# The first phase of an eight-layer graph network as one straight program: front of one graph against back of another

## The chip, the core and the metric

The kernel runs on one core of a Trainium2 chip. Such a core has TensorE (PE, matrix products into PSUM), VectorE (DVE), ScalarE (ACT), GpSimd (POOL) and SyncE (SP, which here only issues DMAs). Each takes its instructions in program order from a queue of its own, and they wait for each other on semaphores. The metric is device time of one execution in microseconds (us); less is better.

## The reference, cut to what matters

x is 16 graphs of 512 nodes with 128 channels, adj is 16 matrices of 512 by 512. Eight layers follow, each added to its input:

```python
x = x + gat(layernorm(x), adj)          # graph attention, softmax over neighbours
x = x + mamba2(layernorm(x))            # short convolution, chunked scan, gate, output product
x = x + gcn(layernorm(x), adj)          # adj @ (x @ W) + b
x = x + top1_experts(layernorm(x))      # 32 small experts, one chosen per node
x = x + gru(layernorm(x), adj)          # 17-tap convolution, distances, messages, gates
x = x + attention_moe(layernorm(x))     # causal attention, then 2 of 8 experts per node
x = x + root_gnn(layernorm(x), adj)
x = x + moe2(layernorm(x))              # 2 of 16 experts per node
```

The graphs do not depend on each other, except that a node sent to an expert gets its row after all rows that earlier graphs sent there (a running count, `place`).

## The kernel before

Everything is float32. There are seven phases: the first phase (the first five layers, then attention and the choice of two experts, with the rows scattered to `moe_in` in memory), a table of expert tiles, the experts, a second phase, and the same three again. The change is in the first phase.

A loop `nc.Fori(0, B // U)` (L1955) runs 8 turns of U = 2 graphs. Each graph of a turn has a lane u = 0 or 1 with buffers of its own: `x`, `xh` (normalised x), `xT`, `adjT`, `work` (15 slots of 128x512) and half of PSUM, `PS[u]` with four banks of 128x512. In a turn every engine runs gat, mamba, gcn, top1, gru, attn in this order (L1975 and after), and in a stage the same step first for lane 0, then for lane 1 (`for u in range(U)`), so both graphs are always in the same stage. The order is written by hand; nothing schedules it. Two places are finer than whole steps: gat's VectorE loop runs two tiles ahead, and attention's row blocks t of both lanes are pipelined (`BLOCKS`).

Every layer starts alike: VectorE takes mean and variance of x (L442, L445, L447), GpSimd raises to the power -1/2 (L458), VectorE normalises (L435), TensorE transposes (L465), ScalarE copies out (L474).

The steps that the prediction names: gat: GpSimd adds the mask (L596). mamba: projection (L614, L616), four-tap convolution on VectorE (L753, L759) and for the B and C channels on ScalarE and GpSimd (L714, L889), tanh (L718, L720), products after the decays (L671, L678), z (L685). gcn: product with `adjT` (L931). top1: eight expert groups (L991, L992), output product (L999). gru: three passes of 17 taps (L1061), distances (L1071), messages (L1077), nine gate products (L1086 to L1088), the gates on ScalarE and VectorE (L1127 to L1165). attn: scores (L1387), maximum (L1468), exponents (L1435), transposes that carry the softmax divisor (L1397), values (L1405), routing.

A turn ends with a barrier of all engines and a clearing of the semaphores (`clear`, L1956, L1931). SyncE loads the transposed adjacency in a turn when gat is done with the plain one, and the next turn's adjacency and x when gru and attention are done with theirs.

Of the kernel before, what the change touches and what calls it, by code (L numbers as in the profile page):

```python
# [15 lines left out]

# [12 lines left out]
P = 128  # L29
# [62 lines left out]
def build_network(nc, d, out):  # L92
# [6 lines left out]
    with ExitStack() as ctx:  # L99
# [396 lines left out]
        def by_graph(u, it):  # L496

            return T * u + it + 1

        def gat_tensor(pe):  # L500
            turn_tensor(pe, 0, lambda u: xh[u], lambda u: pe.wait_ge(S["normed"], nth(0, u)), None)
            for u in range(U):
                pe.wait_ge(S["chan"], nth(0, u))
                nc.tensor.matmul(PS[u][:, 3, :], gat_wdst[:], xT[u][:], start=True, stop=True)
                for t in range(T):
                    mm = nc.tensor.matmul(PS[u][:, 2, t:t + 1], xT[u][:, cols(t)], gat_wa[:, 0:1], start=True, stop=True)
                mm.then_inc(S["gat_halves"], 1)
                for t in range(T):
                    mm = nc.tensor.matmul(PS[u][:, 1, cols(t)], xT[u][:, cols(t)], gat_w[:], start=True, stop=True)
                mm.then_inc(S["gat_products"], 1)  # L510
            for u in range(U):
                for it in range(T):

                    pe.wait_ge(S["gat_p"], by_graph(u, it))
                    if it == 0:
                        pe.wait_ge(S["gat_h"], nth(0, u))
                    if it == 1:
                        pe.wait_ge(S["gat_src"], nth(0, u))
                    if it >= 2:
                        pe.wait_ge(S[f"gat_pT{u}"], it - 1)  # L520
                    for jt in range(T):
                        mm = nc.tensor.transpose(PS[u][:, 1 + it % 2, cols(jt)], work[u][:, it, cols(jt)], ident[:])
                    mm.then_inc(S["gat_p_turned"], 1)
                for it in range(T):
                    pe.wait_ge(S[f"gat_pT{u}"], it + 1)
                    for jt in range(T):
                        mm = nc.tensor.matmul(PS[u][:, 0, cols(it)], work[u][:, 4 + it, cols(jt)],
                                              work[u][:, 8, cols(jt)], start=(jt == 0), stop=(jt == T - 1))
                mm.then_inc(S["gat_out"], 1)

        def gat_scalar(act):
            turn_scalar(act, 0, lambda u: xT[u][:])
            for u in range(U):
                act.wait_ge(S["gat_src"], nth(0, u))
                for it in range(T):
                    nc.scalar.activation(work[u][:, it, :], PS[u][:, 3, :], ACT.Identity,
                                         bias=sm[u][:, 0, it:it + 1]).then_inc(S["gat_sum"], 1)
                act.wait_ge(S["gat_products"], nth(0, u))
                nc.scalar.activation(work[u][:, 8, :], PS[u][:, 1, :], ACT.Copy).then_inc(S["gat_h"], 1)
            for u in range(U):  # L540
                for it in range(T):
                    act.wait_ge(S["gat_max"], by_graph(u, it))
                    nc.scalar.activation(work[u][:, it, :], work[u][:, it, :], ACT.Exp,
                                         bias=sm[u][:, 1, it:it + 1], accum_out=sm[u][:, 2, it:it + 1])\
                        .then_inc(S["gat_p"], 1)
            for it in range(T):
                act.wait_ge(S["gat_p_turned"], by_graph(1, it))
                nc.scalar.activation(work[1][:, 4 + it, :], PS[1][:, 1 + it % 2, :], ACT.Copy).then_inc(S["gat_pT1"], 1)

        def gat_vector(dve, ch):  # L550
            norm_vector(dve, ch, 0, x, xh, lambda u: None, True)
            for u in range(U):
                nc.vector.tensor_scalar(adjT[u][:], adjT[u][:], 0.0, NEG, ALU.is_le, ALU.mult).then_inc(S["gat_penalty"], 1)
                dve.wait_ge(S["gat_halves"], nth(0, u))
                nc.vector.tensor_copy(sm[u][:, 0, 0:T], PS[u][:, 2, 0:T]).then_inc(S["gat_src"], 1)

            tiles = [(u, it) for u in range(U) for it in range(T)]

            def leaky(u, it):
                e = work[u][:, it, :]  # L560
                dve.wait_ge(S["gat_sum"], by_graph(u, it))
# [3 lines left out]
            leaky(*tiles[0])  # L565
            leaky(*tiles[1])
            for u in range(U):
                for it in range(T):
                    e = work[u][:, it, :]
                    if T * u + it + 2 < len(tiles):  # L570
                        leaky(*tiles[T * u + it + 2])
                    dve.wait_ge(S["gat_masked"], by_graph(u, it))
                    nc.vector.tensor_reduce(sm[u][:, 1, it:it + 1], e, AX.X, ALU.max, negate=True).then_inc(S["gat_max"], 1)
                    if u == 1:
                        dve.wait_ge(S["gat_p_turned"], by_graph(0, it))
                        nc.vector.tensor_copy(work[0][:, 4 + it, :], PS[0][:, 1 + it % 2, :]).then_inc(S["gat_pT0"], 1)

            def update(u):
                dve.wait_ge(S["gat_p"], by_graph(u, T - 1))
                ch.link(nc.vector.reciprocal(den[u][:], sm[u][:, 2, 0:T]))  # L580
                dve.wait_ge(S["gat_out"], nth(0, u))
                for t in range(T):
                    ins = nc.vector.scalar_tensor_tensor(out=x[u][:, t, :], in0=PS[u][:, 0, cols(t)],
                                                         scalar=den[u][:, t:t + 1], in1=x[u][:, t, :],
                                                         op0=ALU.mult, op1=ALU.add)
                ins.then_inc(S["x"], 1)
            return update

        def gat_gpsimd(pool, ch):
            rstd_gpsimd(pool, 0)  # L590
            for u in range(U):
                pool.wait_ge(S["gat_penalty"], nth(0, u))
                for it in range(T):
                    e = work[u][:, it, :]
                    pool.wait_ge(S["gat_leaky"], by_graph(u, it))
                    nc.gpsimd.tensor_tensor(e, e, adjT[u][:, it, :], ALU.add).then_inc(S["gat_masked"], 1)  # L596

        def state(u, c):

            return work[u][0:DST, (5, 8)[c // 2], 256 * (c % 2):256 * (c % 2 + 1)]
# [1566 lines left out]
```

## Time and profile before

| | us |
|---|---|
| median of 3 runs (lowest, highest) | 4614.73 (4603.96, 4616.57) |
| the profiled execution's own time | 4601.55 |
| its span, first to last instruction | 4599.5 |
| of it the first phase, first load to last barrier | 2942.9 |
| busy: PE, DVE, POOL, ACT | 2915.5, 2143.7, 1328.6, 1222.6 |

The page of the profile is one execution. Its part 2 cuts the span into 40 slices of 115 us; the first phase is slices 1 to 26. The chain that ended last is only followed back through the last phase there, so for the first phase one reads windows and the order of time instead.
### The profile page before, as it was taken

Reading aid. Unit: us, or ns where it says so; the run is one execution under the profiler, and the core shown is the slowest. Engines: PE = TensorE matmul, PEld = TensorE weight load, DVE = VectorE, ACT = ScalarE, POOL = GpSimd, SP = SyncE. Lnnn points to the kernel's source line nnn. Section 1 sums busy time; section 2 is a strip of 40 time slices with the busy share of each in tenths; the row PEclk is TensorE's granted clock in tenths of the full one; section 3 lists DMA queues with packets and bytes.
Section 4 is the critical chain, followed back from the end, with each engine's and each line's share of the span. In section 5 each row is a group of like instructions: output and inputs, shape, how many; then the busy total and the mean of one; then the engine's idle time right before and its main releaser. Section 6 shows DMA issues by size and latency. Waiting matters only on the chain. (4 is left out here: it accounts for less than half of the span.)

```text
span 4599.5 us, 50069 instructions
## 1 busy us (share of the span) xinstructions
PE 2915.5 (63%) x15606; PEld 2030.3 (44%) x15607; DVE 2143.7 (47%) x6483; ACT 1222.6 (27%) x3075; POOL 1328.6 (29%) x1352
## 2 busy tenths in 40 slices
PE   3786785796687587588678679658873323298200
PEld 2455554554454454455555455436552222166100
DVE  5535625724734743643562572444334555443343
ACT  2223223323323323422322332324330000044100
POOL 3312312312321231331231231220016666600455
PEclk9797797697698688779769769779996656599655
DMA  3000000000000000000000000011112233322235
GB/s 120 10 19 29 5 24 10 19 28 10 19 10 19 28 10 19 28 10 19 29 5 23 10 19 28 10 47 43 45 44 92 95 97 98 83 74 76 60 89 66
DMA packets 205854, 179.89 MB, mean 39 GB/s; under 512 B 25569, under 2 KB 168620, under 8 KB 205004
## 3 DMA queue, kind: packets, MB, share of 16 engines
q1 hardware_dynamic: 145549, 118.35, 8.1%
q0 software_dynamic: 19776, 40.54, 4.0%
q10 hardware_dynamic: 40320, 18.37, 1.4%
q8 instruction: 112, 1.84, 0.2%
q14 instruction: 97, 0.79, 0.1%
HBM read 121.47 MB, written 55.71 MB: 39 GB/s over the span
## 5 line engine op out<-in xcount | busy, mean ns | idle before, releaser
L458 POOL TENSOR_TENSOR rstd<-var,minus_half 128x4 f32<-128x4 f32 x160 | 163.5, 1023 | 1347.0 <-DVE var L447 1346.6
L1281 POOL DMA_INDIRECT work<-moe_out,rows x224 | 217.1, 969 | 753.9 <-DVEq L1287 687.8
L1254 POOL DMA_INDIRECT moe_in<-sent,sent_to x288 | 285.1, 990 | 160.5 <-issue 128.4
L1801 PE MATMUL PS<-experts,work 128*128 x832 | 290.3, 460 | 0.1
L465 PE MATMUL PS<-ident,work 128*128 128x128 f32 x128 | 27.4, 353 | 344.4 <-DVE work L1558 266.2
L1819 PE MATMUL PS<-experts,work 128*128 (+1 forms) x1392 | 211.0, 282 | 0.3
L474 ACT ACTIVATE xT<-PS 128x512 f32<-128x512 f32 x80 | 47.8, 597 | 578.9 <-PE PS L465 578.9
L1397 PE MATMUL PS<-work 128*128 128x128 f32 x1280 | 184.7, 306 | 23.3 <-POOL work L1508 23.3
L1397 PEld LDWEIGHTS PS<-work 128*128 128x128 f32 x1280 | 172.5, 217 | 28.3 <-POOL work L1508 28.3
L1819 PEld LDWEIGHTS PS<-experts,work 128*128 128x128 f32 (+1 forms) x1392 | 177.3, 192 | 3.9 <-issue 1.0
L465 PEld LDWEIGHTS PS<-ident,work 128*128 128x128 f32 x128 | 19.5, 179 | 356.9 <-DVE work L1558 267.0
L1435 ACT ACTIVATE work<-PS,sm 128x128 f32<-128x128 f32 (+3 forms) x256 | 132.4, 526 | 162.5 <-DVE sm L1469 162.5
L435 DVE TENSOR_SCALAR xh<-x,mv,rstd 128x128 f32<-128x128 f32 x448 | 127.3, 361 | 95.5 <-POOL rstd L458 94.3
L1878 DVE SCALAR_TENSOR_TENSOR work<-work,PS 128x341 f32<-128x341 f32 x136 | 69.5, 511 | 213.8 <-ACT work L1870 213.8
L1801 PEld LDWEIGHTS PS<-experts,work 128*128 128x128 f32 x832 | 142.9, 199 | 43.1 <-issue 8.7
L1508 POOL TENSOR_TENSOR work<-ident,sm 128x256 f32<-128x256 f32 x128 | 76.0, 612 | 297.0 <-DVE sm L1482 296.3
L1794 PE MATMUL PS<-ident,work 128*128 128x128 f32 x192 | 58.3, 304 | 159.2 <-DMA work<-moe_in 157.3
L465 PE MATMUL PS<-ident,xh 128*128 128x128 f32 x256 | 55.8, 357 | 142.6 <-DVE xh L435 141.6
L1468 DVE TENSOR_REDUCE sm<-PS 128x2 f32<-128x256 f32 (+3 forms) x128 | 104.9, 819 | 88.3 <-PE PS L1389 88.3
L1810 PE MATMUL PS<-ident,work 128*128 128x128 f32 (+1 forms) x696 | 129.5, 284 | 21.6 <-DVE work L1863 11.4
L442 DVE BATCH_NORM_STATS2 stats<-x 128x6 f32<-128x128 f32 x512 | 111.6, 281 | 48.2 <-issue 33.1
L1145 DVE TENSOR_TENSOR work<-work,adjT 128x512 f32<-128x512 f32 x64 | 44.3, 692 | 188.1 <-ACT work L1118 188.1
(407 smaller groups left out, 7510.1 us busy)
## 6 DMA issues: line engine op xcount, KB each, us to landing
adjT<-in_adj_t_dram SPq DMA_DIRECT2D x32, 1024.0 KB, 8.4
adjT<-in_adj_dram SPq DMA_DIRECT2D x18, 1024.0 KB, 6.4
work<-moe_in SPq DMA_DIRECT2D x192, 64.0 KB, 1.9
moe_out<-work ACTq DMA_DIRECT2D x192, 64.0 KB, 1.5
carry_x<-x SPq DMA_DIRECT2D x32, 256.0 KB, 2.3
x<-carry_x SPq DMA_DIRECT2D x24, 256.0 KB, 4.2
adjT<-moe_in SPq DMA_DIRECT2D x88, 64.0 KB, 1.9
moe_out<-adjT ACTq DMA_DIRECT2D x88, 64.0 KB, 1.5
```

Source lines behind the costliest of these rows:

```text
L435: ins = nc.vector.tensor_scalar(dst[u][:, t, :], src[u][:, t, :], mv[u][:, t, 0:1], rstd[u][:, t:t + 1], ALU.subtract, ALU.mult)
L442: n = ch.mark(nc.vector.bn_stats(stats[u][:, t, :], src[u][:, t, :]))
L458: nc.gpsimd.tensor_tensor(rstd[u][:], var[u][:], minus_half[:], ALU.pow).then_inc(S["rstd"], 1)
L465: mm = nc.tensor.transpose(PS[u][:, 0, cols(t)], src(u)[:, t, :], ident[:])
L1254: nc.gpsimd.indirect_dma_start(out=moe_in, out_offset=bass.IndirectOffsetOnAxis(ap=sent_to[u][:, t, k:k + 1], axis=0), in_=sent[u][:, t, : ...
L1281: nc.gpsimd.indirect_dma_start(out=work[u][:, 9 + 2 * s + k, cols(t)], out_offset=None, in_=moe_out[0:P * TILES(n)], in_offset=bass.Indire ...
L1397: mm = nc.tensor.matmul(PS[u][:, h, cols(s)], work[u][:, 7 + h, cols(s)], shares(u)[:, h, :], start=True, stop=True)
L1435: ins = nc.scalar.activation(work[u][:, 7 + h, 0:w], PS[u][:, h, 0:w], ACT.Exp, scale=HDA ** -0.5, bias=sm[u][:, 1 + t, h:h + 1], accum_ou ...
L1468: ch.link(nc.vector.tensor_reduce(sm[u][:, 5, pair], PS[u][:, pair, 0:w], AX.X, ALU.max))
L1801: mm = nc.tensor.matmul(PS[j % 2][:, 1 + b, 0:hidden], work[j % 2][:, 3, cols((j // 2) % 2)], w(expert[j]), start=True, stop=True)
L1810: mm = nc.tensor.transpose(PS[j % 2][0:w, 3, cols(f)], work[j % 2][:, 8 + (j // 2) % 2, P * f:P * f + w], ident[:])
L1819: mm = nc.tensor.matmul(PS[j % 2][:, 3, 3 * P:4 * P], work[j % 2][0:w, 10 + (j // 2) % 2, cols(f)], down(expert[j], f, w), start=(f == 0 a ...
```

## The change

The loop is gone. The program of the first phase is written out for all 16 graphs, in 17 halves (`two_graphs`, L2079). In half h, graph h runs the front (gat, mamba, gcn, top1; 33 steps) in lane h mod 2, and graph h-1 runs the back (gru, attn with routing; 32 steps) in the other lane. Half 0 has no back, half 16 no front. Each layer's function is now a generator for one graph, with a `yield` after each step, on every engine alike, so that step k means the same on all four. Each engine's queue is the steps F0 B0 F1 B1 ... F31 B31 F32 in strict alternation. Steps F0 to F7 are gat, F8 to F20 mamba, F21 to F23 gcn, F24 to F32 top1; B0 to B8 are gru, B9 to B31 attention and routing (its four row blocks are B15 to B26, three steps each).

```diff
-            with nc.Fori(0, B // U) as turn:
-                    def _(pe):
-                        gat_tensor(pe)
-                        mamba_tensor(pe)
-                        gcn_tensor(pe)
-                        top1_tensor(pe)
-                        gru_tensor(pe)
-                        attn_tensor(pe)
...
+        FRONT_STEPS, BACK_STEPS = 8 + 13 + 3 + 9, 9 + 23
+        def two_graphs(engine, ch, name):
+            ahead = sorted([((k + 0.5) / FRONT_STEPS, 0) for k in range(FRONT_STEPS)]
+                           + [((k + 0.5) / BACK_STEPS, 1) for k in range(BACK_STEPS)])
+            for half in range(B + 1):
+                front = chain.from_iterable(FRONT[name](engine, ch, half) if half < B else ())
+                back = chain.from_iterable(BACK[name](engine, ch, half - 1) if half > 0 else ())
+                for _, which in ahead:
+                    next((front, back)[which], None)
```

The work of a graph stays the same. Within it: gat's four transposed tiles go through three PSUM banks and are copied out by VectorE (tiles 0, 2) and ScalarE (1, 3); before, one lane's were all VectorE's and the other's all ScalarE's. gru's distances stand between the tap passes instead of behind all six. Attention's row blocks follow one another for one graph. The sixteen indirect DMAs of the scatter (L1254), which GpSimd issued in a row under top1, are now issued two at a time in F12 to F15. SyncE's loads and stores are the same ones, graph by graph (`x_in`, `adj_in`, `adjT_in`, `stored` count up). Semaphores are no longer cleared between graphs, so each wait has a count that grows with the graph (`at`, `of_lane`). The second phase changes only in the names of two semaphores.

TensorE at gru in the loop; PS0 and PS1 are the two lanes:

```order
L1061 MATMUL PS0<-g_high0,g_c2_high 128x512 x17
L1061 MATMUL PS0<-g_high0,g_c2_low 128x512 x17
L1061 MATMUL PS0<-g_low0,g_c2_high 128x512 x17
L1061 MATMUL PS1<-g_high1,g_c2_high 128x512 x17
L1061 MATMUL PS1<-g_high1,g_c2_low 128x512 x17
L1061 MATMUL PS1<-g_low1,g_c2_high 128x512 x17
```

and the same engine in half 1, where PS1 is graph 1 in gat and PS0 is graph 0 in gru:

```order
L1138 MATMUL PS0<-g_high0,g_c2_high 128x512 x17
L1147 MATMUL PS0<-work0 128x512 x2
L1138 MATMUL PS0<-g_high0,g_c2_low 128x512 x17
L1147 MATMUL PS0<-work0 128x512 x2
L574 MATMUL PS1<-ident,work1 128x128 x16
L1138 MATMUL PS0<-g_low0,g_c2_high 128x512 x17
L1153 MATMUL PS0<-work0 128x512 x4
L583 MATMUL PS1<-work1 128x128 x16
```

Gat's transposes (L574) and output products (L583) now stand between gru's passes, distances (L1147) and messages (L1153).

VectorE at gru's gates in the loop, one lane's chain behind the other's:

```order
L1154 SCALAR_TENSOR_TENSOR work0<-work0 128x512
L1156 TENSOR_TENSOR work0<-work0,PS0 128x512
L1154 SCALAR_TENSOR_TENSOR work1<-work1 128x512
L1156 TENSOR_TENSOR work1<-work1,PS1 128x512
L1161 TENSOR_TENSOR work0<-xT0,work0 128x512
L1163 SCALAR_TENSOR_TENSOR work0<-work0 128x512
```

and in half 1 (x1 is the front's graph, x0 the back's):

```order
L647 SCALAR_TENSOR_TENSOR x1<-PS1,den1,x1 128x128 x4
L1239 SCALAR_TENSOR_TENSOR work0<-work0 128x512
L1241 TENSOR_TENSOR work0<-work0,PS0 128x512
L1244 TENSOR_TENSOR work0<-xT0,work0 128x512
L1246 SCALAR_TENSOR_TENSOR work0<-work0 128x512
L1248 SCALAR_TENSOR_TENSOR work0<-work0 128x512
L512 BN_STATS stats1<-x1 128x6 x4
L515 BN_AGGR mv1<-stats1 128x2 x4
```

The front's statistics for mamba (L512 on x1) stand behind the five gate steps of the back's graph, which wait for its nine gate products.

TensorE at mamba's middle in the loop, the two lanes' products back to back:

```order
L671 MATMUL PS0<-work0 128x64 x16
L678 MATMUL PS0<-work0 128x256 x4
L671 MATMUL PS1<-work1 128x64 x16
L678 MATMUL PS1<-work1 128x256 x4
L685 MATMUL PS0<-m_in,xT0 128x256 x4
```

and in half 1:

```order
L1464 MATMUL PS0<-work0 128x128 x4
L736 MATMUL PS1<-work1 128x64 x16
L742 MATMUL PS1<-work1 128x256 x4
L1473 MATMUL PS0<-work0 32x128 x4
L748 MATMUL PS1<-m_in,xT1 128x256 x4
L1455 MATMUL PS0<-work0 128x256 x4
```

Between mamba's products of one graph (L736, L742, L748) stand attention's small ones of the other (L1464, L1473, L1455).

## Rows read from the trace of the kernel before

**Rows 1.** Page of the profile: head, parts 1, 2, 3.

```profile
span 4599.5 us, 50069 instructions
...
PE 2915.5 (63%) x15606; PEld 2030.3 (44%) x15607; DVE 2143.7 (47%) x6483; ACT 1222.6 (27%) x3075; POOL 1328.6 (29%) x1352
...
PE   3786785796687587588678679658873323298200
...
PEclk9797797697698688779769769779996656599655
...
q8 instruction: 112, 1.84, 0.2%
```

**Rows 2.** SyncE: first load of the first phase, and the barrier ending each turn.

```profile
49.33 0.42 SPq L1951 DMA_DIRECT2D x<-in_x_dram  x1
...
L1956 SPq EVENT_SEMAPHORE  x8: 17/17/17, 416.5 to 2992.2; - x8
```

**Rows 3.** Windows: one turn of the loop, then its seven stages.

```profile
core 0: us, PE busy (x) PEld busy (x) DVE busy (x) ACT busy (x) POOL busy (x), PEclk, DMA share, GB/s
...
790.00:1157.00 367.00, 271.50 (x1416) 187.31 (x1416) 177.48 (x486) 113.44 (x254) 91.02 (x92) 0.78 0.05 18
...
779.00:823.00 44.00, 21.23 (x137) 17.62 (x138) 29.97 (x94) 15.86 (x33) 15.40 (x11) 0.65 0.15 49
823.00:911.00 88.00, 64.20 (x287) 49.34 (x286) 63.11 (x114) 30.70 (x54) 28.54 (x24) 0.63 0.00 0
911.00:928.00 17.00, 12.10 (x46) 6.59 (x44) 8.23 (x41) 1.19 (x2) 2.69 (x3) 0.90 0.00 0
928.00:982.00 54.00, 48.58 (x216) 29.36 (x217) 13.85 (x66) 11.93 (x18) 17.81 (x19) 0.87 0.05 20
982.00:1055.00 73.00, 64.31 (x228) 39.11 (x227) 20.20 (x44) 22.54 (x36) 3.36 (x9) 0.96 0.08 29
1055.00:1136.00 81.00, 54.89 (x472) 39.97 (x472) 38.17 (x101) 29.10 (x105) 20.88 (x26) 0.81 0.00 1
1136.00:1156.00 20.00, 6.72 (x52) 5.75 (x52) 9.50 (x70) 2.39 (x8) 2.58 (x3) 0.53 0.19 54
```

**Rows 4.** Windows of 10 us in that turn, columns as in Rows 3.

```profile
880.00:890.00 10.00, 10.00 (x39) 8.68 (x38) 3.67 (x3) 0.00 (x0) 4.26 (x6) 0.50 0.01 2
...
1010.00:1020.00 10.00, 10.00 (x37) 6.74 (x36) 1.75 (x3) 1.93 (x4) 0.00 (x0) 1.00 0.00 0
```

**Rows 5.** VectorE, order of time: start, length, line, operation, idle before.

```profile
793.26 1.22 DVE L553 TENSOR_SCALAR adjT<-adjT 128x2048 f32<-128x2048 f32 x1
...
973.57 0.69 DVE L1027 SCALAR_TENSOR_TENSOR x<-PS,x 128x512 f32<-128x512 f32 x1 [26.78 <-PE PS L999]
974.30 0.87 DVE L442 BATCH_NORM_STATS2 stats<-x 128x6 f32<-128x128 f32 x4
...
976.95 1.11 DVE L435 TENSOR_SCALAR xh<-x,mv,rstd 128x128 f32<-128x128 f32 x4 [1.16 <-POOL rstd L458]
```

**Rows 6.** GpSimd, order of time.

```profile
841.04 3.61 POOL L889 TENSOR_TENSOR work<-work 128x509 f32<-128x509 f32 x3 [1.86 <-ACT work L714]
...
975.88 1.04 POOL L458 TENSOR_TENSOR rstd<-var,minus_half 128x4 f32<-128x4 f32 x1 [23.00 <-DVE var L447]
```

**Rows 7.** ScalarE after gru's gates, and VectorE's last step there.

```profile
1046.44 0.69 ACT L1127 ACTIVATE work<-PS,g_half 128x512 f32<-128x512 f32 x1 [5.88 <-PE PS L1088]
...
1052.56 0.69 DVE L1165 SCALAR_TENSOR_TENSOR work<-work 128x512 f32<-128x512 f32 x1
```

**Rows 8.** TensorE: mamba's projection, then the products after its decays.

```profile
834.21 0.95 PE L616 MATMUL PS<-m_in,xT 128*128 128x4 f32 x8
...
875.37 7.09 PE L671 MATMUL PS<-work 128*128 128x64 f32 x32
882.39 3.78 PE L678 MATMUL PS<-work 64*128 64x256 f32 x8
```

**Rows 9.** ScalarE: the tanh of mamba's convolution.

```profile
845.22 1.04 ACT L720 ACTIVATE work<-work 128x1024 f32<-128x1024 f32 x1
```

More of the change, by code:

```diff
@@ L15 @@
 from contextlib import ExitStack
+from itertools import chain
 import concourse.bass as bass
@@ L550, in gat_vector, with at @@
[L550 to L559, printed above, removed]
+        def at(g, k=0, per=1):
+            return per * g + k + 1
@@ new lines, in build_network, with of_lane, stats_vector @@
+        NORMS = ("gat", "mamba", "gcn", "top1", "gru", "attn")
+        TURNS = ("gat", "mamba", "top1", "gru", "attn", "e2")
+        SUMS = ("gat", "mamba", "gcn", "top1", "gru")
+        def of_lane(g, stages, stage):
+            return len(stages) * (g // U) + stages.index(stage) + 1
+        def stats_vector(dve, ch, stage, g):
+            u = g % U
+            for t in range(T):
+                n = ch.mark(nc.vector.bn_stats(stats[u][:, t, :], x[u][:, t, :]))
+            ch.wait(n)
+            for t in range(T):
+                n = ch.mark(nc.vector.bn_aggr(mv[u][:, t, :], stats[u][:, t, :]))
+            ch.wait(n)
+            nc.vector.tensor_scalar(var[u][:], mv[u][:, :, 1], LN_EPS, None, ALU.add).then_inc(S[f"var{u}"], 1)
@@ new lines, in turn, with turned_out @@
+        def turn(pe, stage, g, src):
+            for t in range(T):
+                mm = nc.tensor.transpose(PS[g % U][:, 0, cols(t)], src[:, t, :], ident[:])
+            mm.then_inc(S[f"turned{g % U}"], 1)
+        def turned_out(act, stage, g, dst, scale=None):
+            act.wait_ge(S[f"turned{g % U}"], of_lane(g, TURNS, stage))
+            if scale is None:
+                ins = nc.scalar.activation(dst, PS[g % U][:, 0, :], ACT.Copy)
+            else:
+                ins = nc.scalar.activation(dst, PS[g % U][:, 0, :], ACT.Copy, scale=scale)
+            ins.then_inc(S[f"chan{g % U}"], 1)
@@ L578, in update @@
[L578 to L586, printed above, removed]
@@ new lines, in top1_scalar @@
+        def top1_scalar(act, g):
+            u = g % U
+            yield
+            turned_out(act, "top1", g, xT[u][:])
+            yield
+            yield
+            yield
+            for q in range(G1):
+                act.wait_ge(S["e1_up"], at(g, q, G1))
+                nc.scalar.activation(work[u][:, q, :], PS[u][:, 3 * (q % 2), :], ACT.Relu, bias=e1_b1[:, q:q + 1])\
+                    .then_inc(S["e1_hidden"], 1)
+                if q % 2:
+                    yield
+            yield
@@ L1168, in update @@
[L1168 to L1182 removed]
+                yield
```

1761 lines of the change are left out of this document (958 added, 803 removed).

## The prediction, made before the changed kernel was timed

> **What bounds the kernel now.** I read the page first. TensorE is the busiest engine, 2915.5 us of 4599.5, and the slices show it at 5 to 8 tenths through the first phase, with a granted clock between 0.6 and 0.9 [rows 1]. So no engine is full, and the order of the work counts. Next I took the borders of the phase: it runs from the first load at 49.33 to the last barrier at 2992.2, 2942.9 us, and eight barriers from 416.5 on make a turn (2992.2 - 416.5) / 7 = 368.0 us, 184 for each graph [rows 2]. Third came one turn in windows [rows 3]. PE is busy 271.5 of its 367 us, DVE 177.5, ACT 113.4, POOL 91.0. For one graph that is 136 us of PE work and 48 us in which PE waits. The reader should see in the seven stages where these waits lie: in gat and mamba (21.2 busy of 44, 64.2 of 88) and at both ends of attention, but not in top1 (48.6 of 54) or in gru up to its gates (64.3 of 73). The clock follows: 0.65 and 0.63 in gat and mamba, 0.96 in gru.
>
> The change can only act on the 48 us. Its floor for a half is PE's 136 us. Its ceiling is the two parts one after the other (251, below).
>
> **The sum.** After the change the phase is 15 halves of a length H, a half 0 with a front alone and a half 16 with a back alone. All work per graph is kept, so only the waits have to be found. I walked through one half with the order of each queue, from the moment the top1 output of the half before leaves PE, and put down where PE has nothing it may run.
>
> Wait 1, the start. VectorE must add x (0.69), take the front's statistics and the back's (974.30 to 975.88, 1.5 each with the way to GpSimd), scale the adjacency (1.22) and normalise (1.11) before the first transpose [rows 5, 6]: 0.7 + 3.0 + 1.2 + 1.1 = 6.0. Here it costs 6.0; then PE has work up to the gates, about 38 us with gaps of no more than a few tenths, since gat's chains run beside gru's taps. That is the gain of the change: in the loop the gat stage has 44 - 21.2 = 22.8 us of PE waits for two graphs, 11.4 for one [rows 3].
>
> Wait 2, gru's end. VectorE's queue now holds the front's statistics for mamba behind the back's gates. The chain from the last gate product to the last gate step is 1046.44 to 1053.25, 6.8 us with the other lane's steps in between; alone some 5.7 [rows 7]. Then statistics 1.5, power 1.04, normalising 1.1, the way through transpose and copy 1.9: 11.2, of which PE works 1.7. Wait: 9.5. The front could have begun this chain when its gat output was added, before the last gate products, but nothing may pass in a queue.
>
> Wait 3, the convolution. The projection ends at 835.16 in the loop [rows 8], GpSimd's additions for the same lane run 841.04 to 844.65 [rows 6] and the tanh after them ends at 846.26 [rows 9]; two steps of VectorE follow. For a graph alone, with nothing of attention ready (its normalising stands behind the convolution on VectorE): 5 to GpSimd's start, 3.6, 1.7, 1.2 = 11.5.
>
> Wait 4, from the transposed convolution to the decays: running sum, its parts, differences, exponent, against attention's entry (squares, transpose, q and k, rotation, first scores). The chain takes 29 us, PE's work in it 19.4: 9.5. The two scatters per step that GpSimd issues there have cover; without it they would put 2.5 us before the rotation.
>
> Wait 5, behind the decays (the chain's small steps here and in wait 4 are my estimates from the same turn). PE runs L671 and L678, 7.09 and 3.78 [rows 8], and then z, while VectorE does 3.7 and 2.5 and ScalarE 1.0 in between; attention's blocks 0 and 1 are short. Chain 30, work 21.5: 8.5. The rows bound waits 3 to 5 from both sides: in the loop PE waits 88 - 64.2 = 23.8 us in mamba for two graphs, 11.9 for one, and a mamba quite alone could wait 88 - 32.1 = 55.9 at most [rows 3]; my 29.5 lies between, since attention fills part of what a second mamba filled.
>
> Wait 6, gcn and top1 against blocks 2 and 3 and the routing. PE's work is 6.0 + 24.3 (half of 12.1 and 48.6 [rows 3]) and about 17.5 of attention, 48 in all. Each of the two normalisations waits behind a maximum and a reciprocal of attention on VectorE: 10.7.
>
> Sum: 6.0 + 9.5 + 11.5 + 9.5 + 8.5 + 10.7 = 55.7, so H = 136 + 54 to 56; I take **190 us**, against 184 for a graph in the loop. The gain at gat is outweighed because mamba's chains no longer have a second mamba beside them: in the loop both graphs share each wait.
>
> The two lone halves: for the front the four stages of two graphs last 44 + 88 + 17 + 54 = 203, so one graph needs between 101.5 and 203. PE's own work is half of 146.1, 73, and the waits that the other lane no longer fills are about 62: 135. For the back the stages last 73 + 81 + 20 = 174, bounds 87 and 174, PE work 63, waits 53: 116 [rows 3]. Both lie near the lower end since much of a lone chain is the same length with one graph as with two.
>
> The first loads take 3 us ahead, the last drain and barrier 7. The seven barriers inside, which go, are already in the 184. First phase: 3 + 135 + 15 x 190 + 116 + 7 = 3111, against 2943: **+168 us**. From the profiled execution's own 4601.55 that gives 4770. The median of the runs is 13 above it, so I write 4775.
>
> The other phases keep their instructions and cost nothing. SyncE's order is safe: x of the next graph of a lane is loaded after step B27, four pairs of steps before it is needed, and the adjacencies far earlier. If that cover were gone, a store and a load would stand in each half. Instruction loading: the page counts 112 blocks and 1.84 MB for the instruction queue, 0.2% of the DMA engines' span [rows 1]. Straight code has eight times the loop's text, so even if the number of blocks rose eightfold it would be under 2% of their time. I cost it at nothing, between bounds of -0.5 and +0.5 us per half (a wait of that size at one step), 8 us in all either way.
>
> Bounds of H: not under 136 (no waits), not over 135 + 116 = 251 (no overlap). Each us of H is worth 15. The phase breaks even at H = (2943 - 261) / 15 = 178.8, only 11 under my value.
>
> **A rule and a row.** In the loop PE was busy all of 880 to 890 at a granted 0.50, and all of 1010 to 1020 at 1.00 [rows 4]. The first window is L671, products with 64 columns that follow sparse work. After the change the same products follow the same kind of sparse work, so I keep 7.09 and 3.78. The Trainium skill, "TensorE: Matmul & The Clock Gate", Part 1 (the HAM clock gate), says that activity releases the throttle and that the idle state is the slow one. By that rule a stream into which gru and attention are mixed would hold 2.4 GHz through mamba; the row at 880 does not agree that being busy suffices.
>
> **The rivals.**
>
> The clock stays up. If mamba's products ran at the full clock, L671 and L678 would fall by half of their 10.87, 5.4, and z, the transposes, q and k and the small products by about 5.6 more (an estimate): H = 179, the phase 2946, the time 4605 to 4615. For it: the clock is 0.96 in gru. Against: rows 4, and PE is no denser in steps F10 to F20 than in the loop's mamba. Chance 0.10.
>
> The alternation hides more. My walk lets a step wait whenever the queue holds it; if chains of different kind slip past each other better, say the waits of mamba lie wholly beside attention's blocks (waits 4 and 5 gone, and half of wait 6), H = 190 - 18 - 5 = 167. First phase 261 + 15 x 167 = 2766, -177, time about 4430. For it: every engine is under 75% busy and the stages are of different kind. Against: both parts are chains of single steps. Chance 0.25.
>
> Heads of queues block more than I see: a maximum waits for scores, and behind it stands a normalising, behind that a power. If the waits in F10 to F25 grow by half (15 to 20 us), H = 208, phase 3381, time about 5040. For it: strict alternation in all four queues. Against: before, queues had the same strictness. Chance 0.10.
>
> The straight program does not overlap the halves at all, H near 251: under 0.01.
>
> **How the numbers follow.** The forecast, H between 180 and 200, has 0.55: 4620 to 4925. Hiding more 0.25, of which half lies under 4500. Clock 0.10. Blocking 0.10, nearly all over 4930. The range 4500 to 4930 leaves out about 0.2. A difference of 0.3% (14 us) is about what a measurement of this kernel can tell from no change. Faster by more: 0.25 + 0.04 of the clock's case and the edge of the forecast = 0.29. Within: 0.06. Slower: 0.65.
>
> **What will show it.** The spacing of the stores of x to `carry_x` is H: 190 right, under 179 wrong. In a half's window PE should be busy some 136 us. The idle time of VectorE's statistics for mamba should be charged to gru's gates (wait 2), 5 us or more each; PE's transposes of the convolution should wait some 10 us. The clock should be near 0.5 under mamba's decays; if it is 1.0, the first rival holds. The prediction is wrong if PE is denser than 136 in 179, or if a wait for x or adjacency stands at a half's head.

## The result, and the profile after

| | us |
|---|---|
| median of 4 runs after (lowest, highest) | 4848.69 (4845.53, 4853.79) |
| median of 4 runs before | 4613.85 (4603.96, 4616.57) |
| ratio after to before, 95% interval | 1.0514 (1.0495 to 1.0533) |
| forecast | 4775, range 4500 to 4930, slower 0.65 |

The changed kernel is 5.1% slower, 235 us by the medians, against a forecast of 3.5%. The page of the profile, beside [rows 1]:

```profile
span 4844.6 us, 49612 instructions
...
PE 2940.4 (61%) x15606; PEld 2036.3 (42%) x15607; DVE 2168.9 (45%) x6483; ACT 1216.1 (25%) x3075; POOL 1338.7 (28%) x1336
...
q8 instruction: 99, 1.62, 0.1%
```

Work is the same (15606 matrix products), PE is busy 25 us longer in all, and the span grew by 245.1. So 220 of the 245 us are waiting. The instruction queue moved 99 blocks, not more than the 112 of before: the longer text did not show there.

SyncE in order of time gives the halves; each `carry_x<-x` is the store of one back's graph:

```profile
371.92 0.40 SPq L2109 DMA_DIRECT2D carry_x<-x  x1
...
955.71 0.38 SPq L2109 DMA_DIRECT2D carry_x<-x  x1
...
3095.86 134.06 SPq L2109 DMA_DIRECT2D carry_x<-x  x2
```

From the first of them to the 15th, at 3095.86, are 14 spacings: (3095.86 - 371.92) / 14 = 194.57 us. That is H, forecast at 190 and needed below 178.8. The half ends 20.4 us behind its store (TensorE's last top1 product ends at 976.1, the store is at 955.7), so half 0 ends at 197.7 and half 15 at 3116.3. The first instruction of GpSimd in the next phase stood at 2994.40 before and stands here:

```profile
3242.28 1.07 POOL L1343 DMA_INDIRECT moe_in<-sent,sent_to  x1 [11.56 <-PEq L1787]
```

The first phase therefore lasts until about 3240.1: 148.2 + 15 x 194.57 + 123.8 = 3190.6 us, 247.7 more than the 2942.9 of [rows 2]. The rest of the program, in a window of its own, is unchanged but for 3 us (1607.3 us and 759.20 us of PE before, 2992.2 to 4599.5):

```profile
3240.10:4844.60 1604.50, 760.12 (x4272) 546.09 (x4272) 691.01 (x2492) 313.61 (x1040) 578.76 (x580) 0.72 0.27 72
```

Windows of after, with the columns of [rows 3]: the lone front, one whole half, its six parts (each holds one of the prediction's six waits), the lone back.

```profile
core 0: us, PE busy (x) PEld busy (x) DVE busy (x) ACT busy (x) POOL busy (x), PEclk, DMA share, GB/s
49.50:197.70 148.20, 87.58 (x335) 59.03 (x336) 54.18 (x135) 29.84 (x53) 20.76 (x19) 0.70 0.08 25
976.10:1170.70 194.60, 134.44 (x708) 92.09 (x708) 91.38 (x249) 56.25 (x127) 47.50 (x46) 0.79 0.05 17
976.10:1026.10 50.00, 42.81 (x175) 28.96 (x175) 21.40 (x50) 16.21 (x30) 10.79 (x10) 0.90 0.12 42
1026.10:1042.80 16.70, 7.72 (x22) 4.29 (x22) 7.82 (x28) 3.16 (x5) 2.03 (x2) 0.69 0.00 1
1042.80:1059.00 16.20, 3.12 (x14) 2.57 (x14) 13.35 (x22) 9.54 (x20) 7.55 (x7) 0.55 0.01 4
1059.00:1084.00 25.00, 16.30 (x69) 9.93 (x70) 15.24 (x34) 5.47 (x14) 14.88 (x12) 0.64 0.05 18
1084.00:1106.00 22.00, 14.88 (x86) 11.71 (x86) 8.59 (x13) 4.77 (x18) 4.47 (x8) 0.73 0.00 1
1106.00:1170.70 64.70, 49.59 (x346) 34.64 (x345) 24.98 (x104) 17.09 (x42) 7.78 (x9) 0.87 0.03 9
3116.30:3240.10 123.80, 74.39 (x371) 49.12 (x371) 36.13 (x113) 27.56 (x74) 13.91 (x19) 0.72 0.01 2
```

For one graph PE is busy 134.44 us, 136 before, and waits 60.1, 48 before. What it waited for in that half, by the view of waits (engine, line, releaser: us in total, times, longest):

```profile
PE PS L534 <- DVE xh L523: 14.2, 3, 5.9
PE PS L695 <- DVE work L856: 11.3, 1, 11.3
PE PS L727 <- DVE work L902: 6.5, 1, 6.5
PE PS L1169 <- DVE work L1248: 5.7, 1, 5.7
PE PS L991 <- DVE xh L523: 5.2, 1, 5.2
PE PS L748 <- DVE work L917: 3.5, 1, 3.5
PE PS L534 <- DVE work L1544: 3.0, 1, 3.0
PE PS L755 <- DVE work L923: 2.2, 1, 2.2
```

Every large one ends with a VectorE instruction. VectorE itself is busy 91.38 of 194.6, so it is not full. Its steps come late, either because they stand behind others in a queue or because their chain is long; the experiments are there to tell which.

### The profile page after: what moved, and what is told of

It is laid out like the page before. It is cut to its first block and busy times, and to the rows that moved or that the text cites. A ratio compares the mean times of both kernels' runs of the same rounds, so it can differ in the third digit from the quotient of the medians.

```text
span 4844.6 us, 49612 instructions
## 1 busy us (share of the span) xinstructions
PE 2940.4 (61%) x15606; PEld 2036.3 (42%) x15607; DVE 2168.9 (45%) x6483; ACT 1216.1 (25%) x3075; POOL 1338.7 (28%) x1336
## 5 line engine op out<-in xcount | busy, mean ns | idle before, releaser
L530 POOL TENSOR_TENSOR rstd<-var,minus_half 128x4 f32<-128x4 f32 x96 | 110.5, 1151 | 1254.3 <-DVE var L517 1254.3
L1464 PE MATMUL PS<-work 128*128 128x128 f32 x1280 | 216.8, 342 | 34.5 <-POOL work L1625 34.5
L1464 PEld LDWEIGHTS PS<-work 128*128 128x128 f32 x1280 | 207.2, 253 | 60.0 <-POOL work L1625 41.5
L534 PE MATMUL PS<-ident,xh 128*128 128x128 f32 x256 | 70.0, 435 | 239.9 <-DVE xh L523 239.9
L1625 POOL TENSOR_TENSOR work<-ident,sm 128x256 f32<-128x256 f32 x128 | 91.8, 717 | 372.0 <-DVE sm L1576 370.7
L466 PE MATMUL PS<-ident,work 128*128 128x128 f32 x64 | 13.7, 354 | 265.2 <-DVE work L1679 265.2
L523 DVE TENSOR_SCALAR xh<-x,mv,rstd 128x128 f32<-128x128 f32 x384 | 154.4, 467 | 13.9 <-POOL rstd L530 13.9
L1918 PE MATMUL PS<-ident,work 128*128 128x128 f32 x192 | 58.1, 304 | 158.2 <-DMA work<-moe_in 157.0
L534 PEld LDWEIGHTS PS<-ident,xh 128*128 128x128 f32 x256 | 45.8, 217 | 256.9 <-DVE xh L523 256.9
L662 POOL TENSOR_TENSOR work<-work,adjT 128x512 f32<-128x512 f32 x64 | 106.1, 1685 | 149.8 <-DVE work L630 149.8
L1579 DVE COPY work<-PS 128x256 f32<-128x256 f32 (+1 forms) x64 | 52.8, 825 | 202.1 <-PE PS L1464 202.1
L695 PE MATMUL PS<-ident,work 128*128 128x128 f32 x128 | 31.5, 428 | 180.9 <-DVE work L856 180.9
```

The costliest lines, as they stand in the source:

```text
L523: ins = nc.vector.tensor_scalar(xh[u][:, t, :], x[u][:, t, :], mv[u][:, t, 0:1], rstd[u][:, t:t + 1], ALU.subtract, ALU.mult)
L530: nc.gpsimd.tensor_tensor(rstd[u][:], var[u][:], minus_half[:], ALU.pow).then_inc(S[f"rstd{u}"], 1)
L534: mm = nc.tensor.transpose(PS[g % U][:, 0, cols(t)], src[:, t, :], ident[:])
L1464: mm = nc.tensor.matmul(PS[u][:, h, cols(s)], work[u][:, 7 + h, cols(s)], shares(u)[:, h, :], start=True, stop=True)
L1625: nc.gpsimd.tensor_tensor(shares(u, q), ident[:].unsqueeze(1).to_broadcast([P, 2, P]), sm[u][:, 6, 2 * q:2 * q + 2].unsqueeze(2).to_broadc ...
```

## The experiments

All but e1 and e10 start from the changed kernel (e10 starts from e4), keep its steps and the two graphs of a half, and change only how steps are merged or one or two small things. In the table H and the PE columns are taken over twelve halves, from the third store to the 15th: H is their spacing, "PE" the busy time of TensorE for one half, "waits" the difference. For after that row is

```profile
761.10:3095.90 2334.80, 1613.25 (x8497) 1105.13 (x8496) 1096.14 (x2976) 675.01 (x1527) 569.68 (x553) 0.79 0.05 16
```

so 2334.8 / 12 = 194.57, 1613.25 / 12 = 134.44, and 60.13 are left.

| kernel | median | ratio to before (95%) | H | PE | waits |
|---|---|---|---|---|---|
| after | 4848.69 | 1.0514 (1.0495, 1.0533) | 194.57 | 134.44 | 60.13 |
| e1_loop_written_out | 4576.53 | 0.9933 (0.9917, 0.9950) | - | - | - |
| e2_back_one_earlier | 4788.94 | 1.0389 (1.0372, 1.0407) | 191.14 | 139.43 | 51.71 |
| e3_one_order | 4540.01 | 0.9857 (0.9840, 0.9874) | 174.08 | 131.92 | 42.16 |
| e4_four_orders | 4387.60 | 0.9515 (0.9499, 0.9531) | 163.85 | 132.90 | 30.95 |
| e5_statistics_ahead | 4797.92 | 1.0419 (1.0402, 1.0437) | 191.14 | 133.70 | 57.44 |
| e6_fill_wait3 | 4850.79 | 1.0530 (1.0512, 1.0547) | 194.56 | 139.69 | 54.87 |
| e7_tanh_first | 4794.55 | 1.0409 (1.0392, 1.0427) | 191.14 | 131.90 | 59.24 |
| e8_vector_alone | 4698.81 | 1.0189 (1.0171, 1.0207) | 184.33 | 134.77 | 49.56 |
| e9_tensor_alone | 4797.91 | 1.0407 (1.0390, 1.0425) | 191.15 | 137.32 | 53.83 |
| e10_four_orders_tanh_first | 4379.55 | 0.9502 (0.9483, 0.9520) | 163.85 | 132.90 | 30.95 |
| e12_two_more | 4851.19 | 1.0532 (1.0515, 1.0550) | 194.70 | 133.08 | 61.62 |
| e13_four_more | 4857.53 | 1.0544 (1.0526, 1.0561) | 194.57 | 131.96 | 62.61 |

The expectations speak of a replay of the queues: each queue is taken in its order, each instruction with the duration that the trace of after shows and the semaphores it waits for, starting when its engine is free and its inputs are there. For the strict order it gives 194.9 (e5's expectation has 191.8 as 3.1 less). It keeps every duration fixed, so it can't foresee that a product takes longer or shorter in another order.

### e1: is it the straight program or the merge?

```diff
-            with nc.Fori(0, B // U) as turn:
+            for turn in range(B // U):
```

> The kernel before with its eight turns written out in place of the loop; order of each queue, barriers and clearing of semaphores as before. It separates the straight program from the interleaving. My theory (the loss of 245 us is waits of the interleaving alone): within 15 us of the kernel before, 4600 to 4630. Rival (straight-line code itself costs, for instance because instructions must be fetched that a loop had at hand): a good part of the loss is already here, 4650 to 4850.

Measured 4576.53, below the expected range and 32 us faster than before in the same round (4608.80). The barriers of its turns:

```profile
L1956 SPq EVENT_SEMAPHORE  x8: 17/17/17, 417.3 to 2963.6; - x8
```

are (2963.6 - 417.3) / 7 = 363.8 apart, against 368.0. The written-out code shows no cost of its own, and each turn is 4.2 us shorter. Some 3.1 of them lie at the turn's end: VectorE's first instruction of the next turn starts 4.5 us behind the barrier in the loop and 1.4 us behind it in e1. PE's busy time for a turn is also 0.9 less (269.4 for 270.4). So the merge is charged with more than the 235 us: 4848.69 - 4576.53 = 272.

### e2, e3, e4: the same steps in other orders

e2 puts each back step one place earlier (B0 F0 B1 F1 ...):

```diff
-                           + [((k + 0.5) / BACK_STEPS, 1) for k in range(BACK_STEPS)])
+                           + [((k - 0.5) / BACK_STEPS, 1) for k in range(BACK_STEPS)])
```

e3 gives all engines one written-out merge (F is the front's next step, B the back's), e4 gives each engine its own:

```diff
+            ahead = "FFBFBBFBBFBFFFBFFBFBBFBFBFBFFBBFBFBBBFBFBBFFBFBBFFBFBFFBFBFBFBFBF"     # e3
...
+            ahead = {                                                                      # e4
+                "tensor": "BFFFFBFBBFFFFBFFBBFFFFFBBFBFBBBBBBFBBFBFFBBBFFFBBFBFBFBFBFBFBBFBF",
+                "scalar": "BFFFBFBFFFBFFBFFBFBBFFFBBFFBBBBBFBFBBFFBBBBFFBBFFFBFFBBBFBFBFFBFB",
+                "vector": "FFBFBFFBFFFFFBBFBBFBFFFFBBFBBBFBBBBFBFBFFBBFBFFBFBBFBFFBBFBBBBFFF",
+                "gpsimd": "FBFBFFBFFFBBBBFFFFFFFFFBBBBFBFBBBBBBFFBFFFBBBBFFFFBBBFFBFFBFFBBBB",
+            }[name]
...
-                for _, which in ahead:
-                    next((front, back)[which], None)
+                for which in ahead:
+                    next(front if which == "F" else back, None)
...
             nc.gpsimd.memset(work[u][32:64, 3, :], -1.0).then_inc(S["g_padded"], 1)
+            pool.wait_ge(S["g_padded"], at(g))                                             # e4
```

> The changed kernel with each back step one place earlier: the queues are B0 F0 B1 F1 ... B31 F31 F32 in place of F0 B0 ... F32. Nothing else. My theory (H = 194.6 us is 134 of PE work and 60 of waits in which a step stands at the head of a queue behind a step of the other graph, so the pairing sets them): H falls. A replay of the four queues, with every instruction's duration and dependences from the changed kernel's trace, gives 185.5, so 15 x 9 = 136 less, about 4710 (4680 to 4760). Rival (the mixture of work itself is slow: VectorE and GpSimd disturbing each other, a lower clock, or chains that are long whatever stands beside them): H stays at 193 to 196, 4830 to 4870.

> The changed kernel with another merge of the 33 front and 32 back steps, the same on all four engines, found with the replay of the queues; the steps themselves, both graphs' assignment to the halves and all work stay. Two or three back steps stand together where the front has a chain (gat's softmax, the products after the decays), and the reverse. Queue theory: H = 172, 15 x 22.6 = 339 less than the changed kernel, about 4510 (4450 to 4580), which is faster than the kernel before. Rival (mixture is slow in itself): H over 190, over 4790. Halfway (H near 183, 4680) would say that the replay leaves out something as large as the order.

> As e3_one_order, but each of the four engines has a merge of its own, so a step may stand ahead of the other graph's step on VectorE and behind it on TensorE (and GpSimd waits for its own last fill at the end of step B1). Queue theory: H = 165, 15 x 29.7 = 446 less than the changed kernel, about 4400 (4330 to 4480). Rival: over 4790. If e3 comes as expected and this does not, the orders are tuned to durations that change with the order (clock, VectorE beside GpSimd).

All three are faster than after, and e3 and e4 are faster than before, by 1.4% and 4.9%. e3's 1.4% is small, but its whole interval lies below 1. H came to 191.1, 174.1 and 163.9 where 185.5, 172 and 165 were expected. (In e4 the halves alternate between 158.9 and 168.8 us; 163.85 is their mean.) The same work with the same two graphs beside each other takes 194.57 or 163.85 us by the order alone: the rival of a mixture that is slow in itself falls. Twelve halves of e4, and what TensorE still waited for in two of them:

```profile
675.60:2641.80 1966.20, 1594.77 (x8497) 1082.46 (x8496) 1042.46 (x2977) 673.69 (x1525) 550.66 (x552) 0.83 0.06 19
```

```profile
PE PS L534 <- DVE xh L523: 10.6, 2, 5.3
PE PS L727 <- DVE work L902: 9.7, 2, 4.9
PE PS L706 <- DVE sm L865: 8.6, 2, 4.3
PE PS L1474 <- ACT work L1525: 4.6, 6, 1.0
```

PE is busy 132.90 of 163.85, and the largest single wait is 5.3 where it was 11.3. TensorE no longer waits for the convolution (L695) or for gru's last gate step (L1169) in any full half.

e2 fell short of its expectation, and the table says by what: its waits shrank by 8.4, nearly the 9 expected, but PE's work for a half grew from 134.44 to 139.43 with the same instructions:

```profile
732.90:3026.60 2293.70, 1673.18 (x8497) 1119.53 (x8496) 1119.01 (x2976) 680.63 (x1524) 546.51 (x552) 0.78 0.05 17
```

The granted clock is 0.78 over the halves. The growth lies in single products that ran at the lower level, 1.2 GHz: one record of top1's products L1056 has a median of 1061 ns in e2 and of 595 in after (granted clock 0.50 over one half's of them, from 1118.0 to 1133.8, against 1.00 in after, from 1149.5 to 1161.0). What the order gave, the clock took back in part.

### e5: wait 2 alone

Steps F8 and F9 ahead of B7 in all queues, "FBFBFBFBFBFBFB FFF BBB FB..." from the eighth pair on (blanks added here).

> The changed kernel with steps F8 and F9 (the front's statistics and normalising for mamba) ahead of B7 (the back's gates) in all four queues. This tries wait 2 alone (measured 9.0 us of TensorE idle behind the gate products in the changed kernel). Queue theory: the statistics run while TensorE still works on the gate products, so TensorE has the transposes and the projection (about 7 us of work) to run beside the gate chain; the replay of the queues gives H = 191.8, 3.1 less, 45 us in all: about 4805 (4780 to 4825). Rival (what is gained at one head of a queue is only waited for at the next, as the walk cannot tell): H within 1 of 194.6, 4835 to 4865.

Measured H 191.14 and 4797.92, 50.8 us less than after. In the view of waits of one half, the two small waits behind the gates (2.5 for the normalising, L534, and 0.7 for its copy, L685) are gone. The larger one, 5.7 in after, is still there:

```profile
PE PS L1169 <- DVE work L1248: 6.2, 1, 6.2
```

The statistics did stand behind gates that they do not need, but that was worth only some 2.7 of wait 2's 9.0 us. The transposes now run ahead of the gate chain, and the projection (L685), which could cover it, still stands behind L1169 in TensorE's own queue. The table has 2.7 of the fall in H as waits and 0.7 as cheaper PE work.

### e6: TensorE kept busy in wait 3

```diff
             mm.then_inc(S["m_projected"], 1)
             yield
+            for _ in range(6):
+                nc.tensor.matmul(PS[1 - u][:, 3, :], ident[:], a_cos[:], start=True, stop=True)
             yield
```

> The changed kernel with six products of 512 columns added on TensorE in step F11, where it waits 11.3 us for the convolution; they write a PSUM bank that nobody reads before it is written again, so the output is the reference's. It tries the clock rival by itself: the granted clock is 0.54 in that wait and 0.66 after it. If a busy TensorE keeps its clock, the granted clock after the wait rises toward 1.0 and the 13 us of work in the 21 us after it shrink: H falls by 2 to 4, 4790 to 4820. If the clock there does not matter (waits set the time, my reading): H within 1 of 194.6. If the added products (5 us at full clock, 10 at half) outlast the wait: H rises by up to 2, 4880.

H stays at 194.56. In order of time on TensorE, the added products and the transposes after them:

```profile
1047.27 5.40 PE L692 MATMUL PS<-a_cos,ident 128*128 128x512 f32 x12
1058.72 1.97 PE L697 MATMUL PS<-ident,work 128*128 128x128 f32 x8 [6.06 <-DVE work L858]
```

The wait shrank from 11.3 to 6.1 by what was put into it. Windows of the wait and of the work behind it:

```profile
1047.40:1063.60 16.20, 8.38 (x27) 4.61 (x26) 13.34 (x22) 9.54 (x20) 7.53 (x7) 0.76 0.01 4
1063.60:1088.60 25.00, 16.28 (x69) 9.90 (x70) 15.25 (x33) 5.47 (x14) 14.88 (x12) 0.64 0.05 19
```

The clock rose from 0.55 to 0.76 in the wait, but behind it, where it would have had to pay, it is 0.64 as before. The transposes take the same 1.97. The Trainium skill, "TensorE: Matmul & The Clock Gate", Part 1, says that activity releases the throttle; inside the wait the trace agrees, and behind it, with 6.1 us of waiting between, nothing was left of it. What the clock would do if TensorE worked through to the end of the wait is not shown.

### e7: the convolution's chain

```diff
-            act.wait_ge(S["m_conv_bc"], at(g))
-            nc.scalar.activation(work[u][:, 5, :], work[u][:, 2, :], ACT.Tanh).then_inc(S["m_tanh_bc"], 1)
             act.wait_ge(S["m_conv"], at(g))
             nc.scalar.activation(work[u][:, 3:5, :], work[u][:, 0:2, :], ACT.Tanh).then_inc(S["m_tanh"], 1)
+            act.wait_ge(S["m_conv_bc"], at(g))
+            nc.scalar.activation(work[u][:, 5, :], work[u][:, 2, :], ACT.Tanh).then_inc(S["m_tanh_bc"], 1)
```

and steps B9, B10 ahead of F10. Wait 3 in after, all engines in order of time:

```profile
1047.46 3.58 POOL L946 TENSOR_TENSOR work<-work 128x509 f32<-128x509 f32 x3 [9.54 <-ACT work L779]
1048.89 3.73 DVE L523 TENSOR_SCALAR xh<-x,mv,rstd 128x128 f32<-128x128 f32 x4
1051.01 1.27 POOL L952 TENSOR_TENSOR x<-x,m_blin 128x512 f32<-128x512 f32 x1
1051.08 0.63 ACT L783 ACTIVATE work<-work 128x512 f32<-128x512 f32 x1 [2.40 <-POOL work L946]
1051.62 1.04 ACT L785 ACTIVATE work<-work 128x1024 f32<-128x1024 f32 x1
...
1052.82 1.22 DVE L856 SCALAR_TENSOR_TENSOR work<-work 128x1024 f32<-128x1024 f32 x1
...
1053.96 0.68 DVE L859 SCALAR_TENSOR_TENSOR work<-work 64x512 f32<-64x512 f32 x1
...
1054.10 1.97 PE L695 MATMUL PS<-ident,work 128*128 128x128 f32 x8 [11.31 <-DVE work L856]
```

ScalarE has the tanh of the two ready channels (L785) behind the tanh that waits for GpSimd (L783), so VectorE's product and TensorE's transposes wait for both. Beside GpSimd's additions VectorE's normalising (L523) took 3.73 us.

> The changed kernel with two small moves at wait 3, the convolution: on ScalarE the tanh of the two VectorE channels (L785) stands ahead of the tanh that waits for GpSimd's additions (L783), and steps B9 and B10 (attention's statistics and normalising) stand ahead of F10, so that the normalising no longer runs beside GpSimd's additions, where it took 3.73 us in place of 1.1. Queue theory: the transposes wait for nothing but the additions, H falls by 1.2 (replay) to 2.7 (read off the trace), 18 to 40 us: 4808 to 4831. Rival (the chain from the additions on is the bound by itself): H within 0.5, 4841 to 4857.

The same place in e7, where L783 is now the tanh of the two ready channels and L785 the one behind GpSimd's additions (0.63 from 1039.80, not shown here):

```profile
1026.82 1.11 DVE L523 TENSOR_SCALAR xh<-x,mv,rstd 128x128 f32<-128x128 f32 x4 [1.12 <-POOL rstd L530]
...
1036.15 3.62 POOL L946 TENSOR_TENSOR work<-work 128x509 f32<-128x509 f32 x3 [9.37 <-ACT work L779]
...
1037.70 1.06 ACT L783 ACTIVATE work<-work 128x1024 f32<-128x1024 f32 x1 [0.32 <-DVE work L827]
...
1038.79 2.07 DVE L856 SCALAR_TENSOR_TENSOR work<-work 128x1024 f32<-128x1024 f32 x1
1039.73 2.26 POOL L952 TENSOR_TENSOR x<-x,m_blin 128x512 f32<-128x512 f32 x1
...
1040.78 1.76 DVE L859 SCALAR_TENSOR_TENSOR work<-work 64x512 f32<-64x512 f32 x1
...
1040.91 1.97 PE L695 MATMUL PS<-ident,work 128*128 128x128 f32 x8 [9.43 <-DVE work L856]
```

The normalising now takes 1.11, TensorE begins its transposes 9.4 us behind the projection, not 11.3. H fell by 3.43, more than either expectation; yet the table shows only 0.9 of it as waits and 2.5 as cheaper PE work. The edit did what it should locally, but it made two moves at once, and its price in H can't be read as its own (e12).

### e8, e9: one queue at a time

The merge of one engine is changed and the other three stay strict: VectorE "FBFBFBFBFFBFBFFFBBBBFBFBBFFBFBFBFBFBFBFBFFBFBBFFBFBBFBFBBFBFFBBFF" in e8, TensorE "FBFBFBBFBFBFFBBBBFFFBFFBFFBBFFBBBFFFBBFBFBFBBFFBFBBFFBFBFFBBFBFBF" in e9.

> The changed kernel with another merge in VectorE's queue alone; TensorE, ScalarE and GpSimd keep the strict F0 B0 F1 B1 order. It asks which queue's heads make the waits. Queue theory: most of TensorE's waits end with a VectorE step, so this queue alone gives the largest share. The replay says 9.8 us less for each half: H = 184.8, 15 x 9.8 = 147 less, about 4702 (4670 to 4740). Rival (a step waits wherever it stands since the other queues stay strict): H over 192, over 4810.

> The same with another merge in TensorE's queue alone, the other three strict. The replay says 5.9 us less for each half: H = 188.7, 88 less, about 4760 (4730 to 4790), less than what VectorE's queue gives. If it comes out better than e8_vector_alone, TensorE's own heads were the main thing.

VectorE's queue alone gives 10.2 us a half (149.9 us of time), a third of what four orders give, and as expected. TensorE's cut its waits by 6.3 where 5.9 were expected, but PE work grew by 2.9, and H fell only by 3.4: 4797.91 is above the expected range. ScalarE's and GpSimd's queues were not tried alone, so how the other half of e4's gain divides is not shown.

### e10: the fastest kernel, with the tanh first

> The fastest kernel so far (e4_four_orders, 4388) with the two tanh of the convolution swapped on ScalarE, as in e7_tanh_first. Queue theory: in this order other work stands beside the convolution, so what gave 3.4 us for each half in the strict order gives nothing here by the replay: within 10 us of 4388. Rival (the convolution's chain is a bound by itself, whatever the order): 2 to 3 us less for each half, 4340 to 4360.

H and waits are those of e4 to the hundredth; the medians, 8 us apart, differ by what lies outside those halves. In an order in which TensorE does not wait for the convolution, its chain is no bound.

### e12, e13: how finely H follows a wait

```diff
+            for k in range(2):     # 4 in e13
+                nc.scalar.activation(work[u][:, 11 + k, :], PS[u][:, 2, :], ACT.Identity, bias=m_convb[:, 2:3],
+                                     scale=m_taps[:, 2, 3:4])
             nc.scalar.activation(work[u][:, 2, :], PS[u][:, 2, :], ACT.Identity, bias=m_convb[:, 2:3], scale=m_taps[:, 2, 3:4])
```

> The changed kernel with two more ScalarE instructions (the first product of the convolution, again, into slots nobody reads) ahead of GpSimd's additions: about 1.3 us more on the chain that ends wait 3. It asks how finely H follows a wait. So far H was 194.57, 191.14 (four different kernels: e2, e5, e7, e9), 184.33, 174.08 and 163.85, though their waits differ by other amounts. If H is simply work plus waits: 195.9, 20 us more, about 4869. If H moves in steps of 3.4 us, as those values look: 194.6 (4849) or 198.0 (4900), and TensorE's own work for each half takes up the difference.

> The same with four more instructions, about 2.6 us more on that chain. Work plus waits: H = 197.2, 39 us more, about 4888. Steps: H 194.6 or 198.0, 4849 or 4900, and not the same step for both unless the first already took it.

The wait grew as made, from 11.31 in after to

```profile
1056.60 1.97 PE L695 MATMUL PS<-ident,work 128*128 128x128 f32 x8 [12.53 <-DVE work L859]
```

and in e13

```profile
1063.14 1.97 PE L695 MATMUL PS<-ident,work 128*128 128x128 f32 x8 [13.87 <-DVE work L859]
```

but H did not: 194.70 and 194.57. TensorE's own work for a half fell from 134.44 to 133.08 and 131.96. Twelve halves of e13:

```profile
767.60:3102.40 2334.80, 1583.51 (x8497) 1088.60 (x8496) 1065.08 (x2976) 705.86 (x1575) 569.92 (x553) 0.80 0.05 16
```

The step form of the expectation held, if only in that H did not follow the wait. A wait of 2.6 us more cost nothing for each half (of the 8.8 us between the medians of e13 and after, 6.6 lie ahead of the first store), and e5, e7, e2 and e9, whose waits lie between 51.7 and 59.2, all have an H of 191.14 or 191.15. So the 3.43 us that e5 and e7 gained are one such step, and can't be taken for the price of their edits. Why the period moves in steps of about 3.4 us wasn't tried further.

## Why the prediction was right, and where not

**Right: the sign, and place and size of most terms.** The forecast for the first phase was +168 us and H 190; measured are +248 and 194.57. The waits by the prediction's numbering, from the view of waits (forecast in brackets): 1: 5.7 + 1.5 = 7.2 (6.0). 2: 5.7 + 2.5 + 0.7, with rounding 9.0 (9.5). 3: 11.3 (11.5). 4: 3.0 + 6.5 + 1.0 = 10.5 (9.5). 5: 3.5 + 2.2 + 1.4 = 7.1 (8.5). 6: 15.0 (10.7). The sum is 60.1 for 55.7.

**Wrong: the size of wait 6.** "Each of the two normalisations waits behind a maximum and a reciprocal of attention": the mechanism is there, but the two waits alone are 5.2 (L991) and 5.9 (L534), 11.1, and scores, routing and top1's own small waits add 3.9. This term was 4.3 short. The other five miss by 0.2 to 1.4 in both directions and nearly cancel, so all waits together were 4.4 short.

**Wrong: the rounding.** The prediction's own sum was 136 + 55.7 = 191.7, and it took 190. That is 1.7 a half or 25 us, thrown away; PE's work was 1.6 less than its 136, which cancels it by luck.

**Wrong: the lone front.** Forecast 3 + 135, measured 148.2; the lone back with the end was 123.8 for 116 + 7. Together the two ends account for 11 us, H for 15 x 4.57 = 69: 80 us, the whole gap between +168 and +248. The other phases took back 3.

**Wrong: the reason given for the loss.** The prediction said that mamba's chains "no longer have a second mamba beside them". That pairing is the same in e4, and e4 is faster than before. Half of the 60 us of waits came from the strict alternation in each queue, in which a step that could run stands behind one that can't: e4 leaves 31 us. Of the two queues tried alone VectorE's took off 10.6 (e8) and TensorE's 6.3 (e9). The rival that alternation hides more (H = 167) was wrong for this order. Its number is near e4's 163.9, but by luck, as other waits went than it named. It had waits 4 and 5 gone; in e4 wait 4 is still 4.9 + 4.3 (L727, L706), and what went wholly are the waits at L1169 and L695, the main parts of waits 2 and 3. What holds of it is that work of different kind does fill waits when the order lets it. The words "nothing may pass in a queue" named the cause; the conclusion drawn from it, that the layers don't fit, was not tested by them.

**Wrong: the kept clock of the products after the decays.** The prediction kept 7.09 and 3.78 from [rows 8]; here the same products take 4.10 and 1.99, at a granted 0.73 over that part of the half:

```profile
1084.59 4.10 PE L736 MATMUL PS<-work 128*128 128x64 f32 x32
1088.62 1.99 PE L742 MATMUL PS<-work 64*128 64x256 f32 x8
```

Over the first of them the granted clock is 0.89, and in the whole run one record has a median of 275 ns, 421 before. The higher level came, as the first rival said, but H did not fall to 179, for other products fell to the lower one. One record of the projection has a median of 1061 ns (L685, granted 0.60), 593 before; q and k (L1435, granted 0.62) the same; gcn (L991) 1027, 593 before. PE's work in all is 134.44 for 136. e6, too, raised the clock in one place and gained no time. That rival's mechanism was real in a place and its price was not. (By the rule in the Trainium skill, "TensorE: Matmul & The Clock Gate", Part 1, as the prediction took it, the time would have been 4605 to 4615; it is 4849.)

**Right: what was costed at nothing.** No compute engine waits for a DMA between 400 and 3000 us, so for no x and no adjacency; the longer code shows no cost (e1, 99 blocks), and the other phases are within 3 us.

## What to carry to other kernels

Interleaving two streams of work by hand is two decisions: which stages stand beside each other, and in which order their steps enter each queue. The second was worth 30 us in 195 here, so before an interleaving is given up, list what ends each wait of the busiest engine; if it is an engine at half load, the order of its queue is the first thing to change. Here that queue alone gave a third of what an order for each of the four queues gave. A strict alternation by step count is no neutral choice: it was the slowest of the orders tried here.

## What was not expected of the hardware

**In these kernels the period of the halves moved in steps, and PE's busy time took up what is between.** PE's work for a half lies between 131.9 and 139.4 us in eleven kernels with the same matrix products. H was 194.57, 191.14, 184.33, 174.08 or 163.85 (194.70 in e12): the differences are 3.43, 6.81, 10.25 and 10.23, once, twice and three times about 3.4. And 2.6 us put on a chain that TensorE waits for (13.87 in place of 11.31) left it where it was. So a small edit measured as nothing (e12, e13) or as 3.4 us a half (e5, e7), and neither was its own cost; waits and PE's busy time have to be read apart. That the clock ties them together is argued, not shown.

**VectorE and GpSimd hold each other up.** Four normalising instructions on VectorE took 3.73 us while GpSimd's additions ran and 1.11 without them (e7). With the normalising moved away, the next VectorE step pays: its product with two inputs (L859) took 1.76 beside GpSimd's L952, and that addition 2.26, where they take 0.68 and 1.27 in after. The Trainium skill, "SBUF — State Buffer", "Who interferes with whom", says that the two engines share a port pair as an exclusive lock, and that the one that comes second is fully blocked; the durations here agree with that, since the four instructions ran from 1048.89 to 1052.62 and GpSimd's work from 1047.46 to 1052.28, so that the last of them ends 0.3 behind it. In e7 the four neighbours end one behind the other: L946 at 1039.77, L856 at 1040.86, L952 at 1041.99, L859 at 1042.54. VectorE is busy 86.9 us a half in e4 and 91.3 in after, with the same instructions.

**A loop's turn end cost about 3 us** in this program: from the barrier to VectorE's first instruction are 4.5 us in the loop and 1.4 written out (e1), though instruction blocks moved are as few as 112. The turns differ by 4.2 (368.0 against 363.8), of which 0.9 is PE work.
